# Fetching one edge tile of 56 per round with 128 one-row DMAs issued by SP and ScalarE, in place of one GpSimd gather

## The chip, the cores and the metric

One core of a Trainium2 chip runs the whole program. The metric is the device time of one execution in microseconds (us); lower is better. Five engines have their own instruction streams: PE (TensorE, matmuls), DVE (VectorE), ACT (ScalarE), POOL (GpSimd) and SP (SyncE, which here does nothing but issue DMAs). Each engine executes its stream in order; streams meet at semaphores alone. SP, ACT and POOL issue DMAs; `SPq` and `ACTq` in the profile are their sequencers.

## The reference

A two-layer graph network (GIN) with a residual and a layer norm, all in float32, on 12500 nodes and 200000 edges that are sorted by destination:

```
agg(h)  = (1 + eps) * h + segment_sum(h[src], dst)
h       = relu(relu(agg(x) @ W1a + b1a) @ W1b + b1b)      # features 256 -> 512 -> 512
y       = relu(agg(h) @ W2a + b2a) @ W2b + b2b             # 512 -> 512 -> 256
out     = layernorm(x + y)
```

## The kernel before

The edges are cut into tiles of 128; 14 tiles (`TILES`) make a window of edges, whose destinations lie among at most 128 nodes; 4 windows (`WINS`, index `j`) make a round, and 28 rounds (`ROUNDS`, index `r`) make a layer. There are two layers, so 2 x 28 x 56 tiles. In layer 0 a node's row has 256 features (1 KB), in layer 1 it has 512 (2 KB).

**Gather.** For each tile POOL issues one indirect DMA (`gather_window`, line 381), which brings 128 rows of `table[layer]` (x, or `hidden`) into a slot of the tile `rows`. There are 28 slots, that is two windows; a group of slots is filled again once PE has summed what it held.

**Sum.** For each tile DVE builds a 128 x 128 one-hot matrix (`build_onehot`, line 699), and PE multiplies it by the gathered rows and adds into `sum_ps` (`sum_window`, lines 469 and 475; one more matmul per window, line 469, takes the tile that two windows share). In the profile each float32 matmul stands as two records, so the 14 tiles of a window are "x28". `groups_summed` counts groups of tiles that PE has finished. DVE then adds the node's own row (`window_z`, line 747) from the tile `own`.

**Dense part.** Two windows together are a half `h`. Layer 0: PE transposes `z` (line 488), ACT copies it to `zT` (`copy_transposes`, line 577), PE multiplies by W1a and W1b (`first_products`, line 499), ACT applies relu (`relu_products`, line 587, eight activations), PE multiplies by W2a (`last_product`, line 522), ACT copies to `staged` (`copy_products`, line 595), and SP stores to `hidden` (line 294). `a_ps` has two banks for four blocks of the product, so the third block waits for ACT's first relu. Layer 1: PE transposes, in two banks for four steps, so that the third waits for ACT's first relu copy (line 580); PE multiplies by W2b (`last_product`), DVE adds the residual from the tile `resid` and takes the statistics (`result_half`, lines 761 to 775), ACT normalizes (`normalize`, lines 600 and 604), SP stores to `out`.

**Order within a round.** It is written out by hand. PE in layer 0, for the halves h = 2r-1 and h = 2r: transpose, sum of window j = 0 (2), `first_products`, sum of j = 1 (3), `last_product`. PE in layer 1: sum of j = 0 (2), transpose, sum of j = 1 (3), `last_product`. ACT does for each half what is named above, in the same order. SP (`round_steps`): index loads for j = 0 and 1 of the next round, two stores, index loads for j = 2 and 3 (each waits until the window in whose place the indices go is summed), then `own_load` (four 128-row loads, whose row numbers are read from `base_i`), two stores, and in layer 1 four loads of `resid`. A store waits for the landing of the store before it.

The body of `round_steps` before:

```
                    sp.wait_ge(z_done, r * WINS)
                    sp.nop(nofuse=True)
                    own_load(r, layer)
                    store_windows(r - 1, (0, 1), layer)
                    if layer:
                        sp.wait_ge(z_done, r * WINS + 1)
                        sp.nop(nofuse=True)
                        load_nodes(resid, F_OUT, x, (r - 1) * WINS, range(2, 2 + WINS), layer, resid_loaded)
```

Of the kernel before, what the change touches and what calls it, by code (L numbers as in the profile page):

```python
# [50 lines left out]
NG = len(GROUPS[0])  # L51
RING = 2 * TILES
EARLY = 2
PAD_NODE = 1 << 23
# [18 lines left out]
def build(nc, x, src, dst, src_tiles, dst_tiles, w1a, b1a, w1b, b1b, w2a, b2a, w2b, b2b, eps1, eps2, out):  # L73
    ctx = ExitStack()
    with ctx:
# [14 lines left out]

        rows = sb("rows", [P, RING, F_HID])
        onehot = sb("onehot", [P, 2, 1 + TILES, P])
        src_idx = sb("src_idx", [P, WINS, TILES], I32)
        dst_idx = sb("dst_idx", [P, WINS, 1 + TILES], I32)
# [79 lines left out]
        resid_loaded = sem("resid_loaded")  # L174
        rows_landed = [sem(f"rows_landed{t}") for t in range(RING)]
        onehot_built = sem("onehot_built")
        groups_summed = sem("groups_summed")
# [47 lines left out]
        def load_flag(eng):  # L225
            eng.wait_ge(general_ready, 1)
            return eng.value_load(general_i[0:1, 0:1], min_val=0, max_val=1)

        block_ctx = ctx.enter_context(nc.Block())

        @block_ctx.sync
        def _(sp):
# [64 lines left out]
            for layer in range(2):  # L297
# [37 lines left out]
                if layer:  # L335
                    load_nodes(resid, F_OUT, x, r0 * WINS, (0, 1), layer, resid_loaded)

                def round_steps(r, first):
                    round_loads(r, layer, False, (0, 1))
                    if not first:  # L340
                        store_windows(r - 2, (2, 3), layer)
                    round_loads(r, layer, False, (2, 3))
                    sp.wait_ge(z_done, r * WINS)
                    sp.nop(nofuse=True)
                    own_load(r, layer)
                    store_windows(r - 1, (0, 1), layer)
                    if layer:


                        sp.wait_ge(z_done, r * WINS + 1)  # L350
                        sp.nop(nofuse=True)
                        load_nodes(resid, F_OUT, x, (r - 1) * WINS, range(2, 2 + WINS), layer, resid_loaded)

                round_steps(r0 + 1, True)
# [13 lines left out]
        def _(pool):  # L368
            def gather_window(layer, w, j, r):
# [27 lines left out]
            for layer in range(2):  # L397
# [28 lines left out]
                with pool.Fori(first + 1, first + ROUNDS) as r:  # L426
                    for j in range(WINS):
                        gather_window(layer, r * WINS + j, j, r)

        @block_ctx.tensor  # L430
        def _(pe):
# [17 lines left out]
            for layer in range(2):  # L449
# [11 lines left out]

                def sum_window(w, j, r, bank_waits=True, shared=True):
                    pe.wait_ge(onehot_built, (w + 1) * (1 + TILES))
# [7 lines left out]
                    for t0, t1 in GROUPS[layer]:  # L471
                        for t in range(t0, t1):
                            slot = (j % 2) * TILES + t
                            pe.wait_ge(rows_landed[slot], 16 * (2 * r + j // 2 + 1))
# [52 lines left out]
                for j in range(WINS):  # L527
                    if j == 2 and layer == 0:
                        transpose_half(first_h, 0)
                    if j == 3:  # L530
# [3 lines left out]
                        else:  # L534
                            transpose_half(first_h, 0)
                    sum_window(r0 * WINS + j, j, r0, bank_waits=(layer == 1 or j >= 2), shared=(j > 0))
                last_product(first_h, reused=layer == 1)
# [19 lines left out]
        def _(act):  # L557
# [11 lines left out]
            for layer in range(2):  # L569
# [44 lines left out]
                else:  # L614
                    copy_transposes(first_h)
                    normalize(first_h, 0)
                with act.Fori(r0 + 1, r0 + ROUNDS) as r:
# [217 lines left out]
```

## Time and profile before

| | |
|---|---|
| median of 3 runs | 4032.3 us (4019.0 to 4032.45) |
| profiled execution | 4036.0 us, span of its instructions 4034.2 us |
| PE busy | 3739.7 us (93%) |
| POOL busy | 3000.1 us (74%), 3136 gathers |
| DVE busy, ACT busy | 1032.5 us (26%), 476.0 us (12%) |
| DMA busy share, layer 0 and layer 1 | 0.44 and 0.79 |

Busy time does not count what an engine spends between its instructions. Matmul ends are modelled. The sequencers' own work (register instructions, waits, issuing of DMAs) is in no busy figure; it stands in the timeline and in the source view as SPq or ACTq. Layer 0 runs to about 2020 us, layer 1 from there on.

### The profile page before, as it was taken

What the parts mean: (1) busy time and instruction counts of PE and PEld (TensorE: products, weight loads), DVE (VectorE), ACT (ScalarE), POOL (GpSimd) and SP (SyncE); (2) the same over time, 40 slices, a digit from 0 to 9 for tenths busy, and PEclk for the clock granted to TensorE, in tenths of its full rate; (3) what the DMA queues carried; (4) which work ended last, traced back from release to release, by engine and by line L of the source; (5) the groups of instructions that cost most, each with busy time, mean ns of one, the idle gap of its engine ahead of it and who ended that gap; (6) DMA issues with size and microseconds to landing.
All of it is one profiled execution on the core that took longest, in us unless ns stands there. A gap on an engine that the chain in (4) does not pass through costs nothing.

```text
span 4034.2 us, 45896 instructions
## 1 busy us (share of the span) xinstructions
PE 3739.7 (93%) x12100; PEld 2161.5 (54%) x12100; DVE 1032.5 (26%) x4357; ACT 476.0 (12%) x1010; POOL 3000.1 (74%) x3145
## 2 busy tenths in 40 slices
PE   5999999999999999999989999999999999999998
PEld 4666666666666666666634444444444444444443
DVE  3221222222122222212113223332322333232232
ACT  0111111111111111111100000000000000000001
POOL 6777777777777777777567777777777777777775
PEclk9999999999999999999999999999999999999999
DMA  5444444444444444444377787877778787877876
GB/s 155 123 124 130 126 130 126 130 123 124 130 126 132 126 130 123 124 130 126 99 217 236 234 246 232 247 233 241 237 236 243 233 248 232 242 237 235 243 233 176
DMA packets 350353, 727.96 MB, mean 180 GB/s; under 512 B 125970, under 2 KB 169602, under 8 KB 350332
## 3 DMA queue, kind: packets, MB, share of 16 engines
q0 software_dynamic: 200704, 616.76, 52.5%
q1 hardware_dynamic: 145898, 107.82, 8.6%
q10 hardware_dynamic: 3730, 3.15, 0.2%
q8 instruction: 7, 0.11, 0.0%
q14 instruction: 14, 0.11, 0.0%
HBM read 683.43 MB, written 44.04 MB: 180 GB/s over the span
## 4 chain that ended last, share of the span: by engine, by line
POOL 57%; issue 18%; PE 18%; DMA 4%; POOLq 1%; ACT 1%; DVE 0%; SPq 0%; ACTq 0%; DVEq 0%
POOL rows L381 57%; PE a_ps L499 9%; PE sum_ps L475 7%; DMA rows<-in_x,src_idx 3%; PE b_ps L522 1%; POOLq L374 1%; DMA rows<-hidden,src_idx 1%; PE sum_ps L469 0%; ACT aT L587 0%; DMA before_cut<-in_dst 0%; POOLq L378 0%; DMA dst_idx<-in_dst_tiles 0%; SPq L250 0%; PE b_ps L520 0%; POOLq L376 0%
## 5 line engine op out<-in xcount | busy, mean ns | idle before, releaser
L475 PE MATMUL sum_ps<-rows,onehot 128*128 128x256 f32 (+1 forms) x6272 | 2252.9, 500 | 198.6 <-DMA rows<-in_x,src_idx 117.8
L381 POOL DMA_INDIRECT rows<-hidden,src_idx x1568 | 1498.1, 955 | 514.8 <-issue 473.1
L381 POOL DMA_INDIRECT rows<-in_x,src_idx x1568 | 1500.7, 957 | 486.8 <-issue 449.4
L475 PEld LDWEIGHTS sum_ps<-rows,onehot 128*128 128x128 f32 x6272 | 1131.0, 190 | 1281.3 <-DMA rows<-hidden,src_idx 495.4
L747 DVE SCALAR_TENSOR_TENSOR z<-own,own_scale,sum_ps 128x256 f32<-128x256 f32 (+1 forms) x224 | 137.4, 614 | 2706.8 <-PE sum_ps L475 2518.1
L699 DVE TENSOR_SCALAR onehot<-iota,dst_rel 128x128 f32<-128x128 f32 x3375 | 697.5, 298 | 8.0
L499 PE MATMUL a_ps<-aT,w1b_s 128*128 128x256 f32 x1792 | 401.7, 382 | 31.6 <-ACT aT L587 31.6
L522 PE MATMUL b_ps<-w2a_s,hT 128*128 128x512 f32 x896 | 393.8, 592 | 0.6 <-ACT hT L587 0.6
L499 PEld LDWEIGHTS a_ps<-aT,w1b_s 128*128 128x128 f32 x1792 | 335.9, 190 | 97.5 <-ACT aT L587 54.1
L522 PEld LDWEIGHTS b_ps<-w2a_s,hT 128*128 128x128 f32 x896 | 170.2, 190 | 191.3 <-issue 187.5
L522 PE MATMUL b_ps<-w2b_s,hT 128*128 128x256 f32 x896 | 225.0, 394 | 0.0
L499 PE MATMUL a_ps<-zT,w1a_s 128*128 128x256 f32 x896 | 217.9, 399 | 0.7 <-ACT zT L577 0.7
L499 PEld LDWEIGHTS a_ps<-zT,w1a_s 128*128 128x128 f32 x896 | 176.9, 203 | 34.9 <-ACT zT L577 1.0
L522 PEld LDWEIGHTS b_ps<-w2b_s,hT 128*128 128x128 f32 x896 | 162.1, 191 | 55.2 <-issue 37.5
L587 ACT ACTIVATE aT<-a_ps,b1a_s 128x256 f32<-128x256 f32 x224 | 106.3, 474 | 644.5 <-PE a_ps L499 644.5
L469 PE MATMUL sum_ps<-rows,onehot 128*128 128x256 f32 (+1 forms) x444 | 180.0, 487 | 0.0
L580 ACT ACTIVATE hT<-t_ps,b2a_s 128x256 f32<-128x256 f32 x224 | 94.2, 471 | 618.5 <-PE t_ps L488 618.5
L600 ACT ACTIVATE std<-var_eps 128x2 f32<-128x2 f32 x56 | 11.4, 203 | 1196.0 <-DVE var_eps L770 1196.0
L595 ACT ACTIVATE staged<-b_ps 128x512 f32<-128x512 f32 x112 | 66.9, 597 | 685.2 <-PE b_ps L522 685.2
L587 ACT ACTIVATE hT<-a_ps,b1b_s 128x256 f32<-128x256 f32 x224 | 106.2, 474 | 327.1 <-PE a_ps L499 327.1
L488 PEld LDWEIGHTS t_ps<-ident,z 128*128 128x128 f32 x672 | 78.6, 141 | 103.8 <-issue 58.0
L488 PE MATMUL t_ps<-ident,z 128*128 128x128 f32 x672 | 112.6, 283 | 22.8 <-ACT hT L580 22.2
(58 smaller groups left out, 498.4 us busy)
## 6 DMA issues: line engine op xcount, KB each, us to landing
hidden<-staged SPq DMA_DIRECT2D x112, 256.0 KB, 2.6
own<-hidden SPq DMA_DIRECT2D x112, 256.0 KB
rows<-in_x,src_idx POOLq DMA_INDIRECT x1568, 2.8
rows<-hidden,src_idx POOLq DMA_INDIRECT x1568, 3.8
own<-in_x SPq DMA_DIRECT2D x112, 128.0 KB
resid<-in_x SPq DMA_DIRECT2D x112, 128.0 KB, 3.6
out<-staged SPq DMA_DIRECT2D x112, 128.0 KB, 3.4
dst_idx<-in_dst_tiles SPq DMA_DIRECT2D x225, 7.5 KB
```

Source lines behind the costliest of these rows:

```text
L374: pool.wait_ge(groups_summed, w * NG + g + 1)
L381: pool.indirect_dma_start(out=rows[:, slot, 0:F_TAB[layer]], out_offset=None, in_=table[layer][0:N_NODES, :], in_offset=bass.IndirectOffse ...
L469: nc.tensor.matmul(into, onehot[:, j % 2, 0, :], rows[:, slot, 0:F], start=True, stop=False).then_inc(shared_used, 1)
L475: mm = nc.tensor.matmul(into, onehot[:, j % 2, 1 + t, :], rows[:, slot, 0:F], start=(t == 0 and not shared), stop=(t == TILES - 1))
L488: mm = nc.tensor.transpose(into[:, j * P:(j + 1) * P], z[:, j0 + j, k * P:(k + 1) * P], ident[:, :])
L499: mm = nc.tensor.matmul(a_ps[:, m % 2, 0:NODES_H], w[:, k, m * P:(m + 1) * P], inT[:, k, :], start=(k == 0), stop=(k == blocks - 1))
L522: mm = nc.tensor.matmul(into, hT[:, k, j * P:(j + 1) * P], w_last[layer][:, k, :], start=(k == 0 and layer == 0), stop=(k == MB - 1))
L580: nc.scalar.activation(hT[:, k, :], t_ps[:, k % 2, 0:NODES_H], ACT.Relu, bias=b2a_s[:, k:k + 1]).then_inc(t_read, 1)
L587: nc.scalar.activation(to[:, m, :], a_ps[:, m % 2, 0:NODES_H], ACT.Relu, bias=bias[:, m:m + 1]).then_inc(a_read, 1)
L595: nc.scalar.activation(staged[:, j0 + j, :], b_ps[:, j, :], ACT.Copy).then_inc(b_read, 1)
L699: nc.vector.tensor_scalar(onehot[:, slot, t, :], iota[:, :], dst_rel[:, slot, t:t + 1], None, ALU.is_equal).then_inc(onehot_built, 1)
L747: nc.vector.scalar_tensor_tensor(out=z[:, j, 0:F], in0=own[:, j, 0:F], scalar=own_scale[:, layer:layer + 1], in1=sum_ps[:, j % 2, 0:F], op ...
```

## The change

In every round but the first of each layer (27 of 28), tile 12 of window 3 is no longer gathered by POOL. Its 128 rows come one by one into a new tile `fetched`. At the start of its round's step SP loads 80 of the tile's edge sources into `sp_idx`, and ACT the other 48 into `act_idx`. Each of the two engines reads 16 of them into registers with one load instruction (line 260 of the new kernel), works out each row's address in registers and issues one DMA per row (line 264), which is split in blocks of 128 elements. SP does so in chunks of 32, 32 and 16 rows, ACT in three chunks of 16. PE waits for eight semaphores, one for every 16 rows, ahead of that tile's matmul.

```
+        def fetch_rows(eng, kind, idx, p0, at, n, layer):
+            def blocks(ap):
+                return ap.rearrange("p (c f) -> p c f", f=PART)
+            for c in range(at, at + n, ROWS_SEM):
+                _, nodes = nc.values_load_multi_w_load_instructions(
+                    idx[0:1, c:c + ROWS_SEM], [kind], min_val=0, max_val=N_NODES - 1,
+                    skip_runtime_bounds_check_because="each row's DMA checks its own address in the table")
+                for p, node in enumerate(nodes, start=p0 + c):
+                    eng.dma_start(fetched[p:p + 1, 0:F_TAB[layer] // PART, 0:PART],
+                                  blocks(table[layer][bass.ds(node, 1), :])).then_inc(fetch_landed[p // ROWS_SEM], 16)
...
                 def round_steps(r, first):
+                    load_fetch_idx(sp, sp_idx, 0, SP_ROWS, r, layer, sp_idx_in)
                     round_loads(r, layer, False, (0, 1))
                     if not first:
                         store_windows(r - 2, (2, 3), layer)
                     round_loads(r, layer, False, (2, 3))
+                    sp.wait_ge(sp_idx_in, 16 * (r - layer))
+                    sp.nop(nofuse=True)
+                    fetch_chunk(0)
                     sp.wait_ge(z_done, r * WINS)
                     sp.nop(nofuse=True)
                     own_load(r, layer)
+                    fetch_chunk(1)
                     store_windows(r - 1, (0, 1), layer)
                     if layer:
...
                         load_nodes(resid, F_OUT, x, (r - 1) * WINS, range(2, 2 + WINS), layer, resid_loaded)
+                    fetch_chunk(2)
...
+                        if fetched_tile and j == FETCH_J and t == FETCH_T:
+                            continue
                         pool.indirect_dma_start(out=rows[:, slot, 0:F_TAB[layer]], out_offset=None, in_=table[layer][0:N_NODES, :],
...
+                            if fetched_tile and j == FETCH_J and t == FETCH_T:
+                                for landed in fetch_landed:
+                                    pe.wait_ge(landed, 16 * ROWS_SEM * (r - layer))
+                                mm = nc.tensor.matmul(sum_ps[:, j % 2, 0:F].rearrange("p (c f) -> p c f", f=PART),
+                                                      onehot[:, j % 2, 1 + t, :], fetched[:, 0:F // PART, 0:PART],
+                                                      start=False, stop=False)
+                                continue
...
                 with act.Fori(r0 + 1, r0 + ROUNDS) as r:
+                    load_fetch_idx(act, act_idx, SP_ROWS, ACT_ROWS, r, layer, act_idx_in)
                     for h, j0 in ((2 * r - 1, 2), (2 * r, 0)):
-                        j = 2 - j0
+                        copy_transposes(h)
+                        if j0:
+                            act.wait_ge(act_idx_in, 16 * (r - layer))
+                            act.wait_ge(groups_summed, groups_after((r - 1) * WINS + FETCH_J))
+                            act.nop(nofuse=True)
+                            fetch_chunk(0)
+                        else:
+                            fetch_chunk(2)
                         if layer == 0:
-                            copy_transposes(h)
                             relu_products(h)
                             copy_products(h, j0)
                         else:
-                            copy_transposes(h)
                             normalize(h, j0)
+                        if j0:
+                            fetch_chunk(1)
```

On ACT, in the loop over rounds of layer 0, these instructions stand around the copy of the transposes of h = 2r, in the middle of a round, before the change:

```order
L595 ACTIVATE staged<-b_ps 128x512
L594 REGISTER_ALU
L595 ACTIVATE staged<-b_ps 128x512
L575 REGISTER_ALU
L577 ACTIVATE zT<-t_ps 128x512
L586 ISA
L587 ACTIVATE aT<-a_ps,b1a_s 128x256
L586 REGISTER_ALU
```

and with the change, at the same copy (now line 633), the end of one chunk and the start of the next; "ISA" is the register instruction that works out a row's address:

```order
L264 DMA fetched<-in_x 1x2x128
L264 ISA
L264 DMA fetched<-in_x 1x2x128
L631 REGISTER_ALU
L633 ACTIVATE zT<-t_ps 128x512
L260 TENSOR_LOAD act_idx
L264 ISA
L264 DMA fetched<-in_x 1x2x128
L264 ISA
L264 DMA fetched<-in_x 1x2x128
```

A chunk of one load and 16 rows has moved in ahead of the copy, and another between the copy and the first relu (`aT`).

On SP, in the loop over rounds of layer 1, the last own load is followed before the change by the store of the result:

```order
L260 DMA own<-hidden 128x512
L278 UNCONDITIONAL_BRANCH
L286 REGISTER_ALU
L289 REGISTER_ALU
L292 ISA
L292 TENSOR_LOAD base_i
L292 ISA x2
L294 ISA
L294 DMA out<-staged 128x256
```

and with the change, ahead of the same store (now line 332), by the second chunk of 32 rows, whose end is shown:

```order
L264 DMA fetched<-hidden 1x4x128
L264 ISA
L264 DMA fetched<-hidden 1x4x128
L324 REGISTER_ALU
L327 REGISTER_ALU
L330 ISA
L330 TENSOR_LOAD base_i
L330 ISA x2
L332 ISA
L332 DMA out<-staged 128x256
```

The two stores and the four `resid` loads behind them now stand behind 64 row DMAs that SP issues since the last window of the round before was summed, 32 ahead of the own loads and 32 behind them.

## Rows read from the trace of the kernel before

**Rows 1.** The page: chain of work that ended last, shares of the span by engine.

```profile
POOL 57%; issue 18%; PE 18%; DMA 4%; POOLq 1%; ACT 1%; DVE 0%; SPq 0%; ACTq 0%; DVEq 0%
```

**Rows 2.** The page: the gathers of layer 0 (busy, mean ns | idle before).

```profile
L381 POOL DMA_INDIRECT rows<-in_x,src_idx x1568 | 1500.7, 957 | 486.8 <-issue 449.4
```

**Rows 3.** Timeline of SP in layer 0: start us, us, engine line, what.

```profile
1004.22 0.33 SPq L235 DMA_DIRECT2D src_idx<-in_src_tiles  x1
...
1074.81 0.33 SPq L235 DMA_DIRECT2D src_idx<-in_src_tiles  x1
```

**Rows 4.** Source view of the SP lines that load a node and issue its DMA.

```profile
L258 SPq FUSED_REGOPS  x648: 37/152/159, 38.0 to 3992.1; - x162
L258 SPq TENSOR_LOAD <-base_i x336: 262/268/323, 37.7 to 3991.8; - x168
```

**Rows 5.** The same view of the issuing line, with its copies' time to landing.

```profile
L260 SPq FUSED_REGOPS  x336: 37/37/48, 38.7 to 3992.4; - x168
L260 SPq MOVE own<-in_x x112: 29/29/38, 38.8 to 1928.6; - x112
L260 SPq DMA_DIRECT2D own<-in_x x112: 332/336/373, 38.8 to 1928.7; - x112
...
DMA to landing us min/median/max: 3.0/3.6/4.4
```

**Rows 6.** Timeline of PE and ACT in the round of layer 0.

```profile
1040.08 7.03 PE L522 MATMUL b_ps<-w2a_s,hT 128*128 128x512 f32 x16
...
1047.15 0.60 ACT L595 ACTIVATE staged<-b_ps 128x512 f32<-128x512 f32 x1 [2.84 <-PE b_ps L522]
...
1047.38 0.60 PE L469 MATMUL sum_ps<-rows,onehot 128*128 128x256 f32 x2
...
1056.76 3.62 PE L499 MATMUL a_ps<-zT,w1a_s 128*128 128x256 f32 x16
...
1057.83 0.47 ACT L587 ACTIVATE aT<-a_ps,b1a_s 128x256 f32<-128x256 f32 x1 [9.60 <-PE a_ps L499]
...
1067.95 0.59 PE L469 MATMUL sum_ps<-rows,onehot 128*128 128x256 f32 x2
...
1074.43 7.03 PE L522 MATMUL b_ps<-w2a_s,hT 128*128 128x512 f32 x16
```

**Rows 7.** The DMA view: issues with KB each and median us to landing.

```profile
src_idx<-in_src_tiles SPq DMA_DIRECT2D x224, 7.0 KB, 2.3
```

**Rows 8.** Timeline of SP in a round of layer 1.

```profile
3018.38 0.33 SPq L235 DMA_DIRECT2D src_idx<-in_src_tiles  x1
...
3020.28 3.80 SPq L260 DMA_DIRECT2D own<-hidden  x4
3026.96 5.43 SPq L294 DMA_DIRECT2D out<-staged  x2
3038.02 4.04 SPq L260 DMA_DIRECT2D resid<-in_x  x4
```

**Rows 9.** Timeline of all engines in the same round of layer 1.

```profile
3056.03 0.42 DVE L761 TENSOR_TENSOR staged<-b_ps,resid 128x256 f32<-128x256 f32 x1 [1.90 <-PE b_ps L522]
...
3058.28 1.02 PE L469 MATMUL sum_ps<-rows,onehot 128*128 128x512 f32 x2
...
3058.48 0.42 DVE L761 TENSOR_TENSOR staged<-b_ps,resid 128x256 f32<-128x256 f32 x1 [1.28 <-PE b_ps L522]
...
3060.58 1.09 ACT L604 ACTIVATE staged<-staged,shift,rstd 128x256 f32<-128x256 f32 x2 [0.43 <-DVE shift L775]
...
3071.31 0.60 PE L488 MATMUL t_ps<-ident,z 128*128 128x128 f32 x4
...
3072.90 1.03 PE L469 MATMUL sum_ps<-rows,onehot 128*128 128x512 f32 x2
```

**Rows 10.** Stretch 2020 to 2040 us: busy (x) by engine, PEclk, DMA share, GB/s.

```profile
2020.00:2040.00 20.00, 11.64 (x21) 4.18 (x20) 0.00 (x0) 0.60 (x1) 10.33 (x11) 0.74 0.63 212
```

**Rows 11.** Timeline of PE behind its longest wait of that stretch.

```profile
2030.54 12.20 PE L475 MATMUL sum_ps<-rows,onehot 128*128 128x512 f32 x20 [8.36 <-DMA rows<-hidden,src_idx]
```

More of the change, by code:

```diff
@@ L52 @@
 RING = 2 * TILES
+FETCH_J, FETCH_T = WINS - 1, TILES - 2
+FETCH_SLOT = (FETCH_J % 2) * TILES + FETCH_T
+ROWS_SEM = 16
+SP_CHUNKS = (32, 32, 16)
+ACT_CHUNKS = (16, 16, 16)
+SP_ROWS, ACT_ROWS = sum(SP_CHUNKS), sum(ACT_CHUNKS)
+PART = 128
 EARLY = 2
@@ L92, in build @@
         onehot = sb("onehot", [P, 2, 1 + TILES, P])
+        fetched = sb("fetched", [P, F_HID // PART, PART + 4])
+        sp_idx = sb("sp_idx", [1, SP_ROWS], I32)
+        act_idx = sb("act_idx", [1, ACT_ROWS], I32)
         src_idx = sb("src_idx", [P, WINS, TILES], I32)
@@ L175, in build @@
         rows_landed = [sem(f"rows_landed{t}") for t in range(RING)]
+        sp_idx_in = sem("sp_idx_in")
+        act_idx_in = sem("act_idx_in")
+        fetch_landed = [sem(f"fetch_landed{k}") for k in range(P // ROWS_SEM)]
         onehot_built = sem("onehot_built")
@@ L227, in load_flag, with gathers_to, load_fetch_idx @@
             return eng.value_load(general_i[0:1, 0:1], min_val=0, max_val=1)
+        def gathers_to(j, t, r, layer, first_round):
+            if (j % 2) * TILES + t != FETCH_SLOT:
+                return 2 * r + j // 2 + 1
+            return r + 1 + layer + (0 if first_round and j < FETCH_J else 1)
+        def load_fetch_idx(eng, idx, p0, n, r, layer, loaded):
+            at = ((r * WINS + FETCH_J - layer * N_WIN) * TILES + FETCH_T) * P + p0
+            eng.dma_start(idx[:, :], src[bass.ds(at, n)].rearrange("(a b) -> a b", a=1)).then_inc(loaded, 16)
+        def fetch_rows(eng, kind, idx, p0, at, n, layer):
[8 more added lines that the diff above has]
+                                  blocks(table[layer][bass.ds(node, 1), :])).then_inc(fetch_landed[p // ROWS_SEM], 16)
         block_ctx = ctx.enter_context(nc.Block())
@@ L336, in _, with fetch_chunk @@
                     load_nodes(resid, F_OUT, x, r0 * WINS, (0, 1), layer, resid_loaded)
+                def fetch_chunk(n):
+                    fetch_rows(sp, mybir.EngineType.SP, sp_idx, 0, sum(SP_CHUNKS[:n]), SP_CHUNKS[n], layer)
                 def round_steps(r, first):
+                    load_fetch_idx(sp, sp_idx, 0, SP_ROWS, r, layer, sp_idx_in)
                     round_loads(r, layer, False, (0, 1))
@@ L368, in _, with gather_window @@
         def _(pool):
-            def gather_window(layer, w, j, r):
+            def gather_window(layer, w, j, r, fetched_tile=False):
                 pool.wait_ge(src_loaded[j], 16 * r + 16)
@@ L427, in _ @@
                     for j in range(WINS):
-                        gather_window(layer, r * WINS + j, j, r)
+                        gather_window(layer, r * WINS + j, j, r, fetched_tile=True)
         @block_ctx.tensor
@@ L460, in _, with sum_window @@
                     pe.nop()
-                def sum_window(w, j, r, bank_waits=True, shared=True):
+                def sum_window(w, j, r, bank_waits=True, shared=True, fetched_tile=True):
                     pe.wait_ge(onehot_built, (w + 1) * (1 + TILES))
@@ L473, in sum_window @@
                             slot = (j % 2) * TILES + t
-                            pe.wait_ge(rows_landed[slot], 16 * (2 * r + j // 2 + 1))
+                            if fetched_tile and j == FETCH_J and t == FETCH_T:
[5 more added lines that the diff above has]
+                                continue
+                            pe.wait_ge(rows_landed[slot], 16 * gathers_to(j, t, r, layer, not fetched_tile))
                             mm = nc.tensor.matmul(into, onehot[:, j % 2, 1 + t, :], rows[:, slot, 0:F],
@@ L535, in _ @@
                             transpose_half(first_h, 0)
-                    sum_window(r0 * WINS + j, j, r0, bank_waits=(layer == 1 or j >= 2), shared=(j > 0))
+                    sum_window(r0 * WINS + j, j, r0, bank_waits=(layer == 1 or j >= 2), shared=(j > 0), fetched_tile=False)
                 last_product(first_h, reused=layer == 1)
@@ L616, in _, with fetch_chunk @@
                     normalize(first_h, 0)
+                def fetch_chunk(n):
+                    fetch_rows(act, mybir.EngineType.Activation, act_idx, SP_ROWS, sum(ACT_CHUNKS[:n]), ACT_CHUNKS[n],
+                               layer)
                 with act.Fori(r0 + 1, r0 + ROUNDS) as r:
+                    load_fetch_idx(act, act_idx, SP_ROWS, ACT_ROWS, r, layer, act_idx_in)
                     for h, j0 in ((2 * r - 1, 2), (2 * r, 0)):
-                        j = 2 - j0
+                        copy_transposes(h)
[6 more added lines that the diff above has]
+                            fetch_chunk(2)
                         if layer == 0:
-                            copy_transposes(h)
                             relu_products(h)
```

## The prediction, as it was made before the run

> **What bounds the kernel now.** First the chain of work that ended last [rows 1]: POOL has 57% of it and "issue", the gap between two gathers, 18%. Then the gathers' group [rows 2]: 1500.7 + 486.8 us for 1568 of them, 1.27 us each with a wait now and then; at 56 in a round that is 70.6 us if one takes 1.26, and the SP timeline shows a round of 70.59 us in layer 0 [rows 3]. The pace of POOL's gathers sets the time, in both layers. One gather less in 54 rounds (27 in each layer) is worth at most 54 x 1.26 = 68 us. The question is what the 128 row DMAs cost the two engines that issue them, and who stands behind those.
>
> **The price of one row.** The trace has no such chunk; the nearest is `own_load`, whose four loads are issued 1.15 us apart ((3.80 - 0.34) / 3 [rows 8]). Of this, 37 and 152 ns are register instructions and 268 ns the load of a register [rows 4]; the issue proper is 37 + 29 + 336 ns [rows 5]; the rest, 0.3 us over some seven instructions, is about 0.04 us of gap for each. A row of the new code has the same three issuing instructions: 0.40 + 3 x 0.04 = **0.52 us**. From below: the DMA instruction and one gap alone, 0.37. From above: with the longest issue, 0.373 [rows 5], 0.56. I take 0.52. The load of 16 registers: from below one load, 0.27 + 0.04 = 0.31; from above 16 of them, 4.3 us. It is a single instruction, so I take 0.5, near the lower row. A chunk of 16 rows, c, is then 16 x 0.52 + 0.5 = **8.8 us**.
>
> The Trainium skill's "DMA: Bandwidth & Descriptors", section "Issuing engines are not separate DMA queues", says that issuing from several engines saves only sequencer time, usually small relative to the DMA itself. By that, the issuing would be nothing to sum up and the result would be the gain of 68 us alone; it is one of the rivals below. The same page, section "Latency and other measured facts", gives a floor of about 600 ns for a register load; the trace has 268 ns [rows 4], and the measurement decides. With 0.64 in place of 0.5 the sum would be an estimated 30 us higher.
>
> **Layer 0: two chunks stand before the first relu.** In the middle of a round ACT copies the products to `staged` (from 1047.15, 0.60), and so far had nothing to do then but the zT copy [rows 6]. Now come chunk 1, the zT copy (0.6), chunk 2, and only then relu (0.47). PE, counted from 1047.15 and without waiting for gathers, would start its third block, for which it needs that relu, at 0.23 + 6.48 (one window's sum, 1067.95 to 1074.43) + 1.75 (four matmul records of 0.44) = 8.46. With the change relu ends at 0.6 + c + 0.6 + c + 0.5 = 1.7 + 2c. PE waits 2c - 6.7 = 10.9 us. In the other half the loop's new index DMA (0.5), its landing (2.3 [rows 7]), which ACT waits for, and one chunk stand there: relu ends near 3.5 + c, and PE waits c - 4.9 = 3.9 us. PE's own work is 62.9 us in a round: twice the product by W2a with the transposes (1040.08 to 1047.38, 7.30), two window sums (6.48 each) and the two products between (1056.76 to 1067.95, 11.19) [rows 6]. So 62.9 + 10.9 + 3.9 = 51.3 + 3c = 77.7 us, above POOL's 55 x 1.26 = 69.3. PE becomes the bound, 7.1 us over the round of before.
>
> **Layer 1: SP makes the residual late.** Let A be the end of the last window's sum, 3018.2. So far `resid` is issued from 3038.02 [rows 8] and DVE needs it at 3056.03, A + 37.8 [rows 9]. Now SP needs from A: the index loads and four own loads, 5.9 (to 3020.28 + 3.80); two stores with the wait for the first's landing, 5.43 + 1.0 of address work; then 0.85 to the first `resid` issue, 3.7 to the fourth and 3.6 to its landing [rows 5]: together 20.5 us. In between stand now 64 rows and 4 register loads, 33.3 + 2.0. `resid` lands at A + 55.8, 18 us after DVE wants it. Behind it: DVE's statistics and ACT's normalizing, 3056.03 to 3061.67 less the 1.28 that DVE waited for PE, 4.4 us [rows 9]; then ACT's chunk 1, c; only then the relu copy of the transposes, on which PE's third transpose step waits. From there 1.2 us to the next sum (of the 1.59 between 3071.31 and 3072.90), and 13.0 for the sum of window 3 (3058.28 to 3071.31) [rows 9]. The next A is at 55.8 + 4.4 + 8.8 + 1.2 + 13.0 = **83.2 us**, that is 39.1 + 80 rows + 5 loads, against 70.6. PE has finished all before this at about A + 51 (5.0 + 13.0 + 1.6 + 13.0 + 5.0 + 13.0), so it idles 18 us.
>
> **The clock.** After a wait of 8.36 us PE needed 12.20 us for 20 records [rows 11] that take 0.434 each elsewhere (13.03 us for 30 [rows 9]), so 3.5 us more; the granted clock of that stretch was 0.74, a mix of 1.2 and 2.4 GHz [rows 10]. I add 3.5 us for layer 1's long wait. For the shorter waits of layer 0 I add half, 1.7, with 0 and 3.5 as bounds.
>
> **What costs nothing.** In both layers the indices of the next round's first window are loaded some 40 us later, at about A + 62; PE's longer round covers that, and without it POOL would stall. `own` lands near A + 26, 8 us after `window_z` wants it, but the transposes that read z come 15 us later. PE needs the rows themselves only at the end of window 3, about 15 us after the last chunk's issue (A + 55 in layer 0, A + 61 in layer 1). SP itself is busy some 72 us in a layer 1 round, so not the bound at 83. The DMA rings carry 128 small copies more, a few us in a round.
>
> **The sum.** 27 x (7.1 + 1.7) = 238 us and 27 x (12.6 + 3.5) = 435 us on the profiled execution's 4036.0: 4709 us. That execution lies 3.7 us above the median, so **4705 us**. POOL's 68 us are in neither bound.
>
> **Rivals.**
> - *Only ACT costs.* If the late residual were covered, say because the first store lands at once or a row takes less on SP than on ACT, layer 1 would be bound by POOL (69.3) and layer 0 as above: 4036 + 238 - 35 = 4239 us. For it: SP has long idle stretches [rows 8]. Against: 35 us of issuing stand before 8 + 3.6 us of loading, with 38 us to spare for all. Chance 0.12.
> - *Register loads or rows that cost far more.* Sixteen loads' worth, 4.3 us, makes c 12.6: layer 0 grows by 11.4 and layer 1 by 19 us more, 4709 + 27 x 30.4 = 5530 us. A row at 0.56 with 1.1 per load gives 4709 + 27 x 10 = 4980. Row DMAs that crowd behind gathers on the same rings would show the same sign. Chance of above 5000: 0.13.
> - *Issuing is hidden, faster.* If a row costs ACT and SP less than about 0.37 us, layer 0's 51.3 + 3c and layer 1's 39.1 + 80 rows + 5 loads fall to POOL's pace, and 4036 - 68 = 3968 us remains. It decides at 0.33 to 0.37 for a row. For it: a two-descriptor copy might issue quicker than one with 128 rows. Against: the static 128-row index loads and the address-from-register loads have the same 0.33 [rows 3, 5]. Chance 0.08; 0.04 for a draw at the crossing (0.37 with 0.31 per load gives 70.0 and 70.3 in place of 70.6 twice: 4012).
> - The rest, 0.63, is the forecast.
>
> **Range.** Low: a row at 0.45 with 0.31 per load and no clock term gives c = 7.5, rounds of 73.8 and 76.7: 4036 + 27 x 9.3 = 4290. High: 4980 as above. I give 4280 to 5000. A change under 0.5% (20 us) is about what a measurement of this kernel can't tell from none: faster 0.08, same 0.04, slower 0.88.
>
> **What would show it.** A row every 0.5 us on SP and ACT. In layer 0 PE idles before `first_products`' third block, released by ACT's relu, some 11 us in one half and 4 in the other; rounds near 79. In layer 1 DVE waits for the DMA `resid` about 18 us, PE waits for ACT's hT at the second transposes, rounds near 87. POOL waits for PE in both. Wrong if the rows come at 0.35 us or less, if `resid` lands before A + 40, or if POOL's gathers still follow at 1.26 us without a wait.

## The result, and the profile after

The changed kernel takes 5847.3 us (median of 4 runs, 5834.1 to 5853.6), the kernel before beside it 4032.4. The ratio is **1.451, 95% interval 1.447 to 1.455**: slower by 1815 us, where 673 were predicted, and outside the range (4280 to 5000). The sign was right, and so were the waits of TensorE that it named; the prices were not.

A round of layer 0 now takes 99.0 us (the median over the layer; the round in SP's timeline below, from one issue of the last `src_idx` to the next, has 98.9), where it took 70.59 [rows 3]. A round of layer 1 takes 109.6 where it took 70.6 (medians too). 27 x (99.0 - 70.6) + 27 x (109.6 - 70.6) = 1820 us is the whole loss within rounding, so only the length of a round has to be explained.

The page of the changed kernel: the chain by engine, then by line, which answers to [rows 1], and the gathers of layer 0, which answer to [rows 2].

```profile
PE 28%; SPq 26%; ACTq 25%; issue 11%; DMA 4%; ACT 2%; DVE 1%; POOL 1%; DVEq 0%; POOLq 0%
...
L430 POOL DMA_INDIRECT rows<-in_x,src_idx x1541 | 1469.2, 953 | 1238.1 <-DMA src_idx<-in_src_tiles 700.2
```

POOL had 57% of the chain and has 1%. Half is now the issuing of SP and ScalarE (SPq, ACTq: time of the queues, not of copies). A gather costs POOL what it did (953 ns), but POOL idles 1238.1 us in layer 0 where it idled 486.8, and 700.2 of them it waits for `src_idx`, the index loads that SP now issues late. With 1% of the chain, this is not what ends a round.

The price of what was added, in the source view of the changed kernel (ns min/median/max): the issuing line L264, and L260, the load of 16 registers. These answer to [rows 4, 5].

```profile
L264 SPq FUSED_REGOPS  x4320: 3/37/505, 87.7 to 5792.2; - x197
...
L264 SPq DMA_DIRECT2D fetched<-in_x x2160: 3/562/831, 87.8 to 2732.4; - x197
...
L264 SPq DMA_DIRECT2D fetched<-hidden x2160: 7/577/773, 2857.7 to 5792.3; - x197
...
L264 ACTq DMA_DIRECT2D fetched<-in_x x1296: 568/570/1385, 95.5 to 2728.5; - x186
...
L260 SPq TENSOR_LOAD <-sp_idx x270: 974/1205/1752, 86.5 to 5779.6; - x135
L260 ACTq TENSOR_LOAD <-act_idx x162: 1183/1197/1700, 94.1 to 5800.0; - x162
```

The DMA instruction of a fetched row takes 562 to 584 ns, that of a 128-row load 336. The load of 16 registers takes 1.20 us. A row has one register instruction beside its MOVE (4320 for the 4320 rows of both layers), as was counted, so what a row costs more lies in the DMA instruction alone.

The timeline of SP in layer 0 of the changed kernel (start us, us, what):

```profile
1466.07 0.33 SPq L273 DMA_DIRECT2D src_idx<-in_src_tiles  x1
...
1468.21 26.14 SPq L264 DMA_DIRECT2D fetched<-in_x  x32
1495.96 3.88 SPq L298 DMA_DIRECT2D own<-in_x  x4
1501.04 25.92 SPq L264 DMA_DIRECT2D fetched<-in_x  x32
1528.39 3.56 SPq L332 DMA_DIRECT2D hidden<-staged  x2
1533.47 11.91 SPq L264 DMA_DIRECT2D fetched<-in_x  x16
...
1564.98 0.33 SPq L273 DMA_DIRECT2D src_idx<-in_src_tiles  x1
```

A row comes every (11.91 - 0.56) / 15 = 0.76 us, not every 0.52. SP's longest rest of a round is some 7 us.

The timeline of ScalarE and then TensorE in the same round; the brackets give the idle time before a row and who ended it. They answer to [rows 6].

```profile
1516.64 0.60 ACT L651 ACTIVATE staged<-b_ps 128x512 f32<-128x512 f32 x1 [2.84 <-PE b_ps L578]
1518.00 12.16 ACTq L264 DMA_DIRECT2D fetched<-in_x  x16
1530.28 0.60 ACT L633 ACTIVATE zT<-t_ps 128x512 f32<-128x512 f32 x1 [13.05 <-issue]
1531.89 12.07 ACTq L264 DMA_DIRECT2D fetched<-in_x  x16
1544.10 0.84 ACT L643 ACTIVATE aT<-a_ps,b1a_s 128x256 f32<-128x256 f32 x2 [13.22 <-issue]
...
1530.93 3.78 PE L555 MATMUL a_ps<-zT,w1a_s 128*128 128x256 f32 x8 [7.42 <-ACT zT L633]
1544.63 3.78 PE L555 MATMUL a_ps<-zT,w1a_s 128*128 128x256 f32 x8 [9.91 <-ACT aT L643]
1548.97 9.30 PE L555 MATMUL a_ps<-aT,w1b_s 128*128 128x256 f32 x32 [0.56 <-ACT aT L643]
...
1578.37 1.89 PE L555 MATMUL a_ps<-zT,w1a_s 128*128 128x256 f32 x8
1588.65 3.78 PE L555 MATMUL a_ps<-zT,w1a_s 128*128 128x256 f32 x8 [8.39 <-issue]
1593.00 9.47 PE L555 MATMUL a_ps<-aT,w1b_s 128*128 128x256 f32 x32 [0.56 <-ACT aT L643]
```

The mechanism of layer 0 is the predicted one: chunk, zT copy, chunk, and only then relu, with TensorE waiting for both copies. A chunk with its load is 13.05 us long. And the same eight matmuls take 1.89 us in one place and 3.78 in another. The stretches around the second of these waits (columns as in [rows 10]) say why:

```profile
1531.00:1545.00 14.00, 4.09 (x9) 2.83 (x10) 0.00 (x0) 0.84 (x2) 0.00 (x0) 0.50 0.06 21
1545.00:1558.00 13.00, 12.44 (x40) 9.78 (x40) 3.35 (x16) 2.37 (x5) 4.89 (x6) 0.68 0.27 74
1558.00:1578.00 20.00, 20.00 (x81) 14.60 (x80) 3.91 (x17) 2.27 (x4) 15.13 (x17) 1.00 0.40 114
```

The granted clock is 0.50 (1.2 GHz) while TensorE waits, 0.68 on the work right behind, and 1.00 (2.4 GHz) after that.

Layer 1, timeline of TensorE, SP, DVE and ScalarE in one round of the changed kernel; it answers to [rows 8, 9].

```profile
3950.61 1.92 PE L531 MATMUL sum_ps<-rows,onehot 128*128 128x512 f32 x2
...
4019.22 3.90 SPq L298 DMA_DIRECT2D resid<-in_x  x4
...
4024.85 0.42 DVE L829 TENSOR_TENSOR staged<-b_ps,resid 128x256 f32<-128x256 f32 x1 [28.10 <-DMA resid<-in_x]
...
4028.25 1.09 ACT L660 ACTIVATE staged<-staged,shift,rstd 128x256 f32<-128x256 f32 x2 [0.43 <-DVE shift L843]
4029.61 12.19 ACTq L264 DMA_DIRECT2D fetched<-hidden  x16
4041.91 0.84 ACT L636 ACTIVATE hT<-t_ps,b2a_s 128x256 f32<-128x256 f32 x2 [12.57 <-issue]
...
4042.44 1.11 PE L544 MATMUL t_ps<-ident,z 128*128 128x128 f32 x4 [30.48 <-ACT hT L636]
4043.34 1.92 PE L518 MATMUL sum_ps<-rows,onehot 128*128 128x512 f32 x2
...
4059.24 1.10 PE L526 MATMUL sum_ps<-fetched,onehot 128*128 128x512 f32 x2 [2.03 <-DMA fetched<-hidden]
4060.18 1.02 PE L531 MATMUL sum_ps<-rows,onehot 128*128 128x512 f32 x2
```

The reader is to follow it from A = 3952.5 (the end of the first row) to the next A = 4061.2: `resid` lands, DVE and ScalarE normalize, chunk 1, hT, TensorE's third transpose step, the sum of window 3. These are the predicted links in the predicted order, each at its price.

### The profile page after: what moved, and what is told of

The parts are those of the page before. It is cut to its first block, busy times and chain, and to the rows that moved or that the text cites. A ratio compares the mean times of both kernels' runs of the same rounds, so it can differ in the third digit from the quotient of the medians.

```text
span 5844.8 us, 68030 instructions
## 1 busy us (share of the span) xinstructions
PE 3997.0 (68%) x12100; PEld 2439.7 (42%) x12100; DVE 1031.0 (18%) x4357; ACT 477.4 (8%) x1010; POOL 2935.8 (50%) x3091
## 4 chain that ended last, share of the span: by engine, by line
PE 28%; SPq 26%; ACTq 25%; issue 11%; DMA 4%; ACT 2%; DVE 1%; POOL 1%; DVEq 0%; POOLq 0%
ACTq L264 23%; SPq L264 19%; PE a_ps L555 13%; PE sum_ps L531 7%; PE b_ps L578 7%; SPq L260 2%; SPq L296 2%; ACTq L260 2%; SPq L298 1%; DMA fetched<-hidden 1%; POOL rows L430 1%; DMA resid<-in_x 1%; ACT aT L643 1%; DMA out<-staged 1%; PE sum_ps L526 1%
## 5 line engine op out<-in xcount | busy, mean ns | idle before, releaser
L430 POOL DMA_INDIRECT rows<-hidden,src_idx x1541 | 1465.2, 951 | 1583.8 <-DMA src_idx<-in_src_tiles 1040.7
L531 PE MATMUL sum_ps<-rows,onehot 128*128 128x256 f32 (+1 forms) x6164 | 2116.7, 499 | 29.8 <-DMA rows<-hidden,src_idx 15.5
L430 POOL DMA_INDIRECT rows<-in_x,src_idx x1541 | 1469.2, 953 | 1238.1 <-DMA src_idx<-in_src_tiles 700.2
L531 PEld LDWEIGHTS sum_ps<-rows,onehot 128*128 128x128 f32 x6164 | 1199.7, 195 | 932.4 <-issue 783.5
L555 PE MATMUL a_ps<-zT,w1a_s 128*128 128x256 f32 x896 | 364.4, 577 | 684.1 <-ACT aT L643 415.7
L555 PEld LDWEIGHTS a_ps<-zT,w1a_s 128*128 128x128 f32 x896 | 251.4, 292 | 776.0 <-ACT aT L643 442.2
L555 PE MATMUL a_ps<-aT,w1b_s 128*128 128x256 f32 x1792 | 514.1, 457 | 31.6 <-ACT aT L643 31.6
L555 PEld LDWEIGHTS a_ps<-aT,w1b_s 128*128 128x128 f32 x1792 | 416.4, 236 | 145.9 <-ACT aT L643 70.7
L518 PE MATMUL sum_ps<-rows,onehot 128*128 128x256 f32 (+1 forms) x444 | 229.2, 603 | 125.3 <-DVE onehot L767 125.3
L763 DVE TENSOR_SCALAR dst_rel<-dst_idx,base_all 128x15 f32<-128x15 int32 x225 | 56.2, 250 | 1053.0 <-DMA dst_idx<-in_dst_tiles 1021.9
L829 DVE TENSOR_TENSOR staged<-b_ps,resid 128x256 f32<-128x256 f32 x112 | 47.6, 425 | 907.4 <-DMA resid<-in_x 770.7
```

The lines of the kernel that those rows point to most:

```text
L518: nc.tensor.matmul(into, onehot[:, j % 2, 0, :], rows[:, slot, 0:F], start=True, stop=False).then_inc(shared_used, 1)
L555: mm = nc.tensor.matmul(a_ps[:, m % 2, 0:NODES_H], w[:, k, m * P:(m + 1) * P], inT[:, k, :], start=(k == 0), stop=(k == blocks - 1))
```

## The experiments

**Which engine's rows cost what.** First the tile is left out altogether (on ScalarE its index load and chunks too), then each engine's rows are fetched alone. What is not fetched is missing from the sum.

```diff
-                    load_fetch_idx(sp, sp_idx, 0, SP_ROWS, r, layer, sp_idx_in)
-                    fetch_chunk(0)
...
-                                                      onehot[:, j % 2, 1 + t, :], fetched[:, 0:F // PART, 0:PART],
+                                mm = nc.tensor.matmul(into, onehot[:, j % 2, 1 + t, :], rows[:, slot, 0:F], start=False, stop=False)
```

> The gather of the one tile is left out and nobody fetches its rows; PE multiplies what its slot held before, so this part of the sum is wrong. It shows the most that the change could bring. If POOL's pace is the only bound: 54 gathers of 1.26 us less, 3964 us. If PE or the DMA rings were the bound beside it: 4032 us.

Measured 3959.7, ratio 0.984 (0.982 to 0.985). Before, POOL's pace was the bound, and what the change could win is 66 us (68 predicted).

> Only ACT's 48 rows are issued, SP's 80 are not; PE waits for ACT's and multiplies what the slot held, so this tile's part of the sum is wrong. Theory: ACT's chunks alone set the round of layer 0 (it stays near 99 us), while in layer 1 the residual is in time again and only chunks 1 and 2 press a little (about 74 us): 4032 + 27 x 32 = about 4890 us. Rival, SP's lateness sets layer 0 as well: its round falls clearly below 99.

> Only SP's 80 rows are issued, ACT's 48 are not; PE waits for SP's and multiplies what the slot held, so this tile's part of the sum is wrong. Theory: in layer 0 SP's own stream is now the bound, some 20 us of other work and 66 us of rows, a round of 86 us; in layer 1 the late residual still sets it, about 95 us: 4032 + 27 x 40 = about 5110 us. Rival, SP alone is hidden in layer 0: a round of 70 us and about 4690 us.

ScalarE's 48 rows alone: 4928.9, ratio 1.224 (1.222 to 1.227), rounds of 99.0 and about 75. SP's 80 alone: 5330.2, ratio 1.324, rounds of 92 and 98, above what was expected. Layer 0 of the changed kernel is ScalarE's doing (99.0 with or without SP's rows); layer 1 needs both (75 and 98 alone, 109.6 together). The chain of the kernel with SP's rows alone:

```profile
SPq 71%; issue 18%; DMA 6%; PE 3%; POOL 1%; DVE 1%; ACT 0%; DVEq 0%; POOLq 0%; ACTq 0%
```

In the middle of either layer SP never rests for more than 2.7 us there. So its queue is full by itself at 92 to 98 us a round: it is a bound of its own, which the prediction had put at 72.

**What sets the price of a row: fewer pieces, or more?** Each row cut into 16 pieces in place of 2 (layer 0) or 4 (layer 1).

```diff
-PART = 128
+PARTS = 16
-                return ap.rearrange("p (c f) -> p c f", f=PART)
+                return ap.rearrange("p (c f) -> p c f", c=PARTS)
```

> The changed kernel, but each row's DMA is cut into 16 blocks (16 floats each in layer 0, 32 in layer 1) in place of 2 and 4. Theory A, a DMA that is cut into fewer than 16 pieces costs its issuing engine more: the DMA instruction falls from 562 ns to about 336 as in the loads of 128 rows, a row from 0.75 to 0.52 us, rounds to about 86 and 88 us, the time to about 4900 us. Theory B, the price comes with the single row or with the burst: instruction and time stay, 0.56 us and 5850 us. Theory C, it grows with the pieces: above 0.6 us a row, 6000 us and more.

Measured 5420.3, ratio 1.346 (1.344 to 1.349), rounds of 92.1 and 100.1; SP's DMA instruction takes 506 ns in both layers. The number of pieces is worth 56 to 71 ns of a row, not the 226 above 336 ns. None of the three theories holds, and most of the price stayed open.

**A price list.** In the kernel before, SP issues thirteen further DMAs a round in its idle time of layer 0, one form to a line.

```diff
+                    _, v = nc.values_load_multi_w_load_instructions(base_i[0:1, 16:32], kind, **kw)
+                    sp.dma_start(short[16:32, :], x[bass.ds(v[0], 16), :]).then_inc(probed, 16)
+                    sp.dma_start(short_blocks[0:1, :, 0:128], two(x[bass.ds(v[1], 1), :])).then_inc(probed, 16)
...
```

> The kernel before, with 13 DMAs and five register loads added on SP once a round of layer 0, one source line each; what they fetch is not used. Loads of 1, 2, 4, 8 and 16 registers from one tile. If a load is priced by its registers, they take about 0.27, 0.33, 0.45, 0.7 and 1.2 us; if it has one price, all take 0.27. DMA instructions, where 336 ns stood for 128x256 and 562 ns for the fetched rows. Theory A, the cut into pieces is priced (a third dimension in the pattern): 128x2x128 and 1x2x128 take about 560, 128x256, 16x256 and 1x256 about 336. Theory B, one partition is priced: 1x256 and 1x2x128 take 560, 128x256 and 128x2x128 take 336. Theory C, fewer than 16 pieces is priced: 1x256, 2x256 and 1x2x128 take 560, all the others 336, 1x16x16 too. Theory D, it is many of them close behind each other that is dear: all take 336 here. A row whose address is a constant in the program takes the same as one with a register by all four. SP has about 50 us to spare in a round of layer 0, so the kernel should take under 4100.

It took 4023.7 us. Source view, DMA instructions on SP by line (ns min/median/max), and the loads of 1, 2, 4, 8 and 16 registers:

```profile
L350 SPq DMA_DIRECT2D tall<-in_x x27: 354/355/355, 97.0 to 1926.0; - x27
...
L352 SPq DMA_DIRECT2D tall_blocks<-in_x x27: 647/652/692, 98.3 to 1927.3; - x27
...
L356 SPq DMA_DIRECT2D short<-in_x x27: 275/278/286, 100.9 to 1929.8; - x27
...
L358 SPq DMA_DIRECT2D short<-in_x x27: 320/321/328, 102.6 to 1931.5; - x27
L359 SPq DMA_DIRECT2D short_blocks<-in_x x27: 717/721/728, 103.1 to 1932.0; - x27
L360 SPq DMA_DIRECT2D short<-in_x x27: 558/572/575, 104.0 to 1932.9; - x27
...
L363 SPq DMA_DIRECT2D short_blocks<-in_x x27: 585/600/601, 106.5 to 1935.0; - x27
...
L349 SPq TENSOR_LOAD <-base_i x27: 267/276/282, 96.6 to 1925.5; - x27
L351 SPq TENSOR_LOAD <-base_i x27: 527/627/830, 97.4 to 1926.4; - x27
L353 SPq TENSOR_LOAD <-base_i x27: 306/311/315, 99.1 to 1928.0; - x27
L355 SPq TENSOR_LOAD <-base_i x27: 737/751/771, 99.9 to 1928.9; - x27
L357 SPq TENSOR_LOAD <-base_i x27: 1191/1203/1224, 101.2 to 1930.1; - x27
```

In order the DMA rows are 128x256, 128x2x128, 2x256, 16x256, 1x2x128, 1x16x16, and 1x2x128 with a constant address. **The third dimension is what costs, theory A:** here every form that has one takes 572 to 721 ns, and the plain ones here 278 to 355, with few partitions or 128, a register or a constant in the address. (One plain row, right behind a form with three dimensions, took 418.) The loads follow their registers roughly (0.28 for one, 0.75 for 8, 1.20 for 16); why two registers take 0.63 stays open.

It does not hold for every such form. Among the loads of the weights, which stand once at the start of the kernel before, the first has a third dimension too (128x2x512) and took ScalarE 391 ns, little more than the 355 of a plain 128-row form on SP; its row stands under "Why the prediction was wrong". What sets these forms apart stays open.

**The changed kernel without the third dimension.** Each row fetched as one piece, all else as it was.

```diff
-        fetched = sb("fetched", [P, F_HID // PART, PART + 4])
+        fetched = sb("fetched", [P, F_HID])
-                    eng.dma_start(fetched[p:p + 1, 0:F_TAB[layer] // PART, 0:PART],
-                                  blocks(table[layer][bass.ds(node, 1), :])).then_inc(...)
+                    eng.dma_start(fetched[p:p + 1, 0:F_TAB[layer]],
+                                  table[layer][bass.ds(node, 1), :]).then_inc(...)
```

> The changed kernel with each fetched row as one piece of 256 or 512 elements where it was cut into pieces of 128; all else as it was. A row should take 0.41 us where it took 0.75, a chunk of 16 with its register load 7.8 where it took 13.1. Theory A, the prediction's sums hold and only their prices were wrong: layer 0 has rounds of 51.3 + 3 x 7.8 = 74.7 and something for the clock, layer 1 of 39.1 + 80 x 0.41 + 5 x 1.2 = 77.9 and something: 27 x 4.1 + 27 x 7.3 + 4026 = 4335 without the clock, 4470 with 5 us a round for it. Theory B, SP's full queue was most of it: at 61 us of work in a round SP has slack again, its rows cost nothing, and only the three chunks on ScalarE are left, shorter by 5 us each: rounds of 75 to 78 and 71 to 72, 4190 to 4290.

Measured **4421.6, ratio 1.099 (1.097 to 1.101)**: of 1815 us, some 1420 were the third dimension. Its issuing line and its timeline of ScalarE and TensorE in layer 0:

```profile
L261 SPq DMA_DIRECT2D fetched<-in_x x2160: 224/228/328, 88.6 to 2092.4; - x197
...
1032.91 6.27 ACTq L261 DMA_DIRECT2D fetched<-in_x  x16
1039.30 0.60 ACT L628 ACTIVATE zT<-t_ps 128x512 f32<-128x512 f32 x1 [7.15 <-issue]
...
1047.77 3.78 PE L550 MATMUL a_ps<-zT,w1a_s 128*128 128x256 f32 x8 [5.83 <-ACT aT L638]
```

228 ns where 562 stood. With c = 7.15 and a row every (6.27 - 0.23) / 15 = 0.40 the prediction's own sums give 51.3 + 21.5 = 72.8 and 39.1 + 32.2 + 6.0 = 77.3, and the measured rounds are 75.1 and 80. That is theory A, with 2 to 3 us a round for the clock: in layer 0 the eight matmuls behind the wait of 5.83 us take 3.78 us for 1.89 (behind one of 2.37 they take 2.00), and in layer 1 the sum behind the long wait for hT takes 15.5 us for 13.0. The Trainium skill's "DMA: Bandwidth & Descriptors", section "Why a DMA increments its semaphore by 16 and not by 1", says that for a copy on fewer than 16 engines the issuing sequencer writes the missing semaphore counts itself. No run here shows such a write by itself. If a one-row copy has it, it is no large price: the DMA instruction of such a row takes 228 ns in all, less than the 336 of a 128-row load.

**Does the last chunk's landing end the round?** In layer 1 the changed kernel's chain runs at times through the landing of the last `fetched` rows (the 2.03 us in the timeline above). ScalarE's third chunk taken away, its 16 rows left out:

```diff
-ACT_CHUNKS = (16, 16, 16)
+ACT_CHUNKS = (16, 16)
```

> The changed kernel without ScalarE's third chunk: 112 rows are fetched, 80 by SP and 32 by ScalarE, and 16 rows of the tile are left out. Theory A: in layer 1 the landing of that last chunk ends the round, and in layer 0 it holds the relu of the second half up by 8 us with 4 more for the clock; without it both layers fall to what SP's own queue takes (92 and 98 us with its 80 rows alone): 26 x 21.5 + 27 x 27 + 4026 = 5310 to 5380. Theory B: in layer 1 it is the lateness of own and resid plus ScalarE's other chunk; layer 0 falls to about 92, layer 1 by no more than 5 us: 5520 to 5600.

Measured 5589.9, ratio 1.389 (1.387 to 1.391), rounds of about 93 and 105.8. Theory B: layer 1 gives back 3.8 us only, so the landing is a small part.

**SP's part: how much it issues, or what stands behind it?** SP's 80 rows alone, in one piece, first in the changed kernel's places and then behind all urgent loads.

> SP's 80 rows alone, each as one piece; POOL gathers nothing of the tile, ScalarE fetches nothing, 48 rows are left out. Against the kernel with the same 80 rows in pieces of 128 (5330) only the price of a row is other. Theory A, SP's total decides: 80 x 0.41 + 5 x 1.2 + some 22 for the rest is 61 us, under the round's 69: 3960 to 3990. Theory B, what counts is that own, stores and resid stand behind chunks: 15 us later in place of 26, layer 1 at 39.1 + 38.8 = 78, layer 0 unchanged: 4150 to 4200.

```diff
-SP_CHUNKS = (32, 32, 16)
+SP_CHUNKS = (16, 16, 48)
-                    fetch_chunk(0)
                     sp.wait_ge(z_done, r * WINS)
                     sp.nop(nofuse=True)
                     own_load(r, layer)
-                    fetch_chunk(1)
+                    fetch_chunk(0)
                     store_windows(r - 1, (0, 1), layer)
+                    fetch_chunk(1)
```

> The same 80 rows of SP alone in one piece each (48 rows left out, as in the kernel that this is compared with, 4118), in another order: nothing ahead of the own load, 16 rows behind it, 16 behind the stores and 48 behind the resid load, where it was 32 ahead of own and 32 ahead of stores and resid. SP's work in a round is the same 61 us. Theory A, own and resid standing behind chunks is what layer 1 still pays (75 us a round against 69.5 to 70.6): now at most 16 us later than before, both layers at 69 to 70.5, 3965 to 4000. Theory B, it is the amount of SP's work or the fetch's memory traffic: as before the move, 4110 to 4125. Theory C, the last 48 rows now land after window 3 wants them: longer, over 4130, with TensorE waiting for fetched.

In the first places 4117.7, ratio 1.023 (1.022 to 1.025), with layer 0 free (69.1) and layer 1 at 75; behind the urgent loads **3978.5, ratio 0.990 (0.988 to 0.991)**, with 69 and 70. The second differs in order alone, so the 3.3% between them (some 135 us) are the lateness of `own`, the stores and `resid`, which no run separates. And 80 rows in SP's idle time cost little: 0.990 against the 0.984 without them, some 25 us.

**Rows in pieces of 128 there, and fewer indices for POOL.** 48 rows in pieces of 128 were put on SP in three chunks of 16 behind `own`, the stores and `resid`, with the other 80 left out. Then POOL gathered those 80, so that nothing was left out; there SP's 48 rows came in one piece each.

> SP alone fetches 48 rows of the tile, in three chunks of 16 that stand behind the own load, behind the stores and behind the resid load; POOL gathers none of it, ScalarE fetches nothing, and the other 80 rows of the tile are left out (its product uses the rows that are there). Theory A: what SP can fetch for nothing is its idle time. At 0.75 a row and 1.2 a load this is 39.6 us on top of about 25 us that SP spends otherwise, 65 of 69.5: the time is that without the tile, 3960 to 3990. Theory B: the rows' lateness costs whatever SP's total is. A chunk ahead of the resid load makes that 13 us later, and the third chunk lands after window 3 wants it: layer 1 is 5 to 10 us a round longer, 4100 to 4230.

```diff
+                            pool.indirect_dma_start(out=fetched[0:P - SP_ROWS, 0:F_TAB[layer]], out_offset=None, in_=table[layer][0:N_NODES, :],
+                                                    in_offset=bass.IndirectOffsetOnAxis(ap=src_idx[0:P - SP_ROWS, j, t:t + 1], axis=0)
+                                                    ).then_inc(rest_landed, 16)
```

> The same 48 rows by SP, whole rows in one piece, and POOL gathers the other 80 of the tile with one gather of 80 indices into the same tile, so that all work is done. Theory A: a gather's price follows its rows, so POOL saves 48 of 128 of a gather that is worth 2.4 us a round: 3995 to 4005 where the 48 rows are free. Theory B: a gather has one price whatever its rows: 4020 to 4035, as before. If the one-piece row is cheaper than the two-piece row, SP's DMA instruction is under 562 ns here. If the lateness of the rows costs as theory B of the kernel with 48 rows has it, 4150 to 4300.

The first took 3989.9, ratio 0.992 (0.990 to 0.993): free but for some 30 us. The second took 4021.7, ratio 1.000 (0.999 to 1.001), and its source view has

```profile
L424 POOL DMA_INDIRECT fetched<-in_x,src_idx x27: 897/902/912, 151.5 to 1979.6; - x27
```

902 ns for 80 indices against 957 for 128 [rows 2]: a gather can only be taken off POOL whole.

**A version that beats both.** SP alone fetches the tile in every second round: 64 rows in the round before and 64 in its own, in one piece, behind the urgent loads; in the other rounds POOL gathers it.

```diff
+CHUNKS = (16, 16, 32)
+HALF_ROWS = P // 2
+                with sp.Fori(0, TILES_FETCHED - 1) as k:
+                    round_steps(r0 + 2 + 2 * k, False, 1, k)
+                    round_steps(r0 + 3 + 2 * k, False, 0, k + 1)
```

> Nothing left out: the tile is fetched in every second round only, by SP alone, 64 rows in the round before and 64 in its own round, rows in one piece, chunks of 16, 16 and 32 behind own, the stores and resid; in the other rounds POOL gathers it. SP's extra work is 64 x 0.41 + 4 x 1.2 = 31 us a round, less than the 40 that the kernel with 48 rows in two pieces had. Theory A, POOL's pace is the bound and this work fits into SP's idle time: 26 of 54 tiles are off POOL, so half of the 66 us that the kernel without the tile is faster: 3990 to 4000. Theory B, SP's issuing takes back what POOL gains, as in the kernel with 48 and 80 rows: 4015 to 4035. Theory C, the rows land too late for window 3: over 4050.

Measured **3992.7, ratio 0.992 (0.990 to 0.993)**, with nothing left out: 33 us under the kernel before, which is 26 gathers x 1.26. Its chain:

```profile
POOL 43%; PE 27%; issue 16%; DMA 7%; SPq 4%; POOLq 1%; ACT 1%; DVE 0%; ACTq 0%; DVEq 0%
```

## Why the prediction was wrong

**The step that failed is "The price of one row".** It took the DMA instruction of a 128-row load, 336 ns, for that of a one-row DMA with a third dimension (562), and put the load of 16 registers near that of one (0.5 against 1.2 us). So c became 8.8 us where it is 13.1: 16 x 0.226 = 3.6 us are the DMA instruction and 0.7 the load. The range failed there too: the row's upper bound was 0.56, from the longest issue of `own_load`, and a row takes 0.76. The trace had no one-row copy with a third dimension, but it had larger copies with one, the loads of the weights at its start, which the prediction did not look at (ns min/median/max; 128x2x512 and 128x4x256):

```profile
L564 ACTq DMA_DIRECT2D w1a_s<-in_L_gnn_W1a x1: 391/391/391, 33.0 to 33.0; - x1
...
L564 ACTq DMA_DIRECT2D w2b_s<-in_L_gnn_W2b x1: 732/732/732, 34.5 to 34.5; - x1
```

Each stands there once, so they give no price. As an upper bound they would have put a row at 0.73 + 0.07 + 3 x 0.04 = 0.92 us, and the true 0.76 inside the row's bounds.

**Layer 0, point by point.** The waits of 2c - 6.7 and c - 4.9 are borne out: with c = 13.1 they are 19.5 and 8.2. Measured are 7.42 + 9.91 with 1.9 of slowed work between them, 19.2 together, and 8.39. The three chunks are 3 x 4.3 = 12.9 us a round over the forecast. **The clock** was the second miss: the slowed products cost 1.89 + 2.1 = 4.0 us in one half (3.78 for 1.89, and 9.30 for 32 matmuls of which 16 take 3.62 at full clock, as those of [rows 6] do) and 1.89 + 2.2 = 4.1 in the other, 8.1 a round where 1.7 stood and 3.5 was the bound. Each wait has its own slowed stretch behind it, and there are two in a round. 62.9 + 19.5 + 8.2 + 8.1 = 98.7, measured 99.0.

**Layer 1, link by link**, from A:

| link | predicted | measured |
|---|---|---|
| `resid` has landed and DVE starts | 55.8 | 4024.85 - 3952.5 = 72.3 |
| statistics and normalizing | 4.4 | 4.5 |
| ScalarE's chunk 1 | 8.8 | 12.6 |
| to the sum of window 3 | 1.2 | 1.4 |
| that sum, with the clock | 13.0 + 3.5 | 17.9 |
| next A | 86.7 | 108.7 |

The first link contains 64 rows and 4 loads, and 16.5 of the 22 us that are missing; the chunk has 3.8. In the last, 2.0 is the wait for the fetched rows, which stood under "What costs nothing", and 2.9 the clock, near the 3.5. The late `own` stood there too: in this round DVE waits for it, builds the next one-hot matrix late, and TensorE waits 5.88 us for that. The 30.48 us that TensorE then waits for hT hide it.

**In total** the prices make 27 x (12.9 + 20.3) = 896 us of the 1142 that the forecast lacked, and layer 0's clock 27 x 6.4 = 173. The remaining 73 are mostly the wait for the last chunk and rounding.

**"SP itself is not the bound" was wrong as well**, by the same price: its 72 us are 92 to 98, and its 80 rows alone bind both layers at that. In layer 0 of the changed kernel ScalarE's waits hide it. What was right: POOL's pace as the bound before and its worth (68 us, measured 66), that the gain comes into neither sum, and which operations TensorE waits for at the third blocks. POOL, which was to wait for PE in both layers, waits mostly for its indices (700.2 of 1238.1 us in layer 0).

**The rivals.** "Register loads or rows that cost far more" had the side right, and its chance of 0.13 was too low. Its two numbers rested on other prices than the measured ones: 5530 on a load of 4.3 us, which takes 1.2, and 4980 on a row of 0.56, which takes 0.76. "Only ACT costs" (4239) is not what ScalarE's rows alone gave (4928.9, with rounds of 75 in layer 1 where the rival had 69.3). "Issuing is hidden, faster" (3968) is what 80 rows come to (3978.5) once they are plain pieces behind SP's urgent loads; in pieces of 128 and mostly ahead of them the same 80 cost 1370 us over the kernel without the tile. The Trainium skill's "DMA: Bandwidth & Descriptors", section "Issuing engines are not separate DMA queues", calls the time to initiate a DMA usually small relative to the DMA itself. Here what it cost hung on the form of the copy and on its place in the queue: 3978.5 in the one case, 5330.2 in the other.

## What to carry to other kernels

Price a DMA by the form of its pattern, from a row of that very form: for the one-row copies here a third dimension cost the issuing engine more than partitions or bytes did, so try a small copy as one plain piece. An engine's idle time can be used for many small DMAs only behind the loads that others wait for, and its total with them must stay under the round: check both sums. Where a new long wait stands before matmuls, add the slow clock behind each such wait, not once a round; and when a forecast rests on a price that no row shows, its range must reach to a multiple of it.

## What the runs showed of the hardware

- The DMA instruction on SP takes 228 ns for a row in one piece, issued back to back; 278 to 355 for plain forms of 2 to 128 partitions; 506 for a row in 16 pieces, 562 for one in 2, 577 for one in 4, and 572 to 721 for forms with a third dimension that stand among others. ScalarE's takes 232 for a row in one piece and 570 for one in 2, but 391 for a 128x2x512 load that stands once.
- A load of 16 registers takes 1.20 us on ScalarE and in the median on SP (1.0 at the start of a chunk of 32 rows and 1.5 in its middle), of 8 registers 0.75, of one 0.27.
- A gather of 80 indices takes POOL 902 ns, one of 128 takes 950 to 957.
- In the stretch of 14 us that holds TensorE's wait of 9.9 us the granted clock was 0.50, in the 13 us behind it 0.68, and then 1.00.
